# Attention scores of a graph network: destination terms spread by DMA and masked on GpSimd, instead of products on TensorE

### Which function is being tuned?

```python
# layer 0, eight heads
scores = a_src[:, :, :, None] + a_dst[:, :, None, :] + b_att[None, :, None, None]
scores = leaky_relu(scores, 0.2); scores = where(mask, scores, -1e30)
out = relu(einsum('bhij,bhjk->bhik', softmax(scores), xh))
x = layernorm(x + out)
# layers 1 to 3, one head
scores = si[:, :, None] + sj[:, None, :] + attn_b[l]
scores = leaky_relu(scores, 0.2); scores = where(mask or self, scores, -inf)
h = layernorm(x + softmax(scores) @ x) * g1 + beta1
x = layernorm(h + gelu(h @ W1 + b1) @ W2 + b2) * g2 + beta2
```

### What does the change do?

The rows of destination terms of a group are written by ScalarE to SBUF, stored to DRAM, and read back by one DMA per head that gives the same row to all 128 partitions; for a unit the four columns of destination terms are stored and read back in the same way. GpSimd adds the edges (now bf16) in place, VectorE takes the maximum from SBUF, and ScalarE's leaky step reads SBUF and writes in place. TensorE's score products, the turning of the destination terms, the splitting in a high and a low part, and the early slots' filler products (`keep_warm`) are gone. `w0` has six buffers instead of four. The loads of W1, W2 and the adjacency move into the slots of SyncE's loop.

```diff
-    RX, RS, RE0, RE1, RW, RG = 8, 4, 2, 6, 4, 4
+    RX, RS, RE0, RE1, RW, RG = 8, 4, 2, 6, 6, 4
...
+            def head_terms_out(k):
+                sp.wait_ge(s_xb_free, 3 * k + 3)
+                sp.dma_start(head_terms[k], rows0[:, :]).then_inc(s_rows_out, 16)
+            def head_terms_in(k, h):
...
+                wait(sp, s_hb, n - RW + 1)
+                sp.wait_ge(s_rows_out, 16 * (k + 1))
+                sp.dma_start(w0[:, n % RW, :], all_partitions(head_terms[k, h], NG)).then_inc(s_hd[n % RW], 16)
+            def unit_terms_through(k, l):
+                r = rank[k, l]
+                sp.wait_ge(s_sd, (r + 1) * G)
+                sp.dma_start(unit_terms[r].rearrange("(g p) -> p g", g=G), sd[:, r % 2, G:2 * G],
+                             allow_slow_non_contiguous=True)\
+                  .then_inc(s_sd_out, 16)
+                sp.wait_ge(s_sd_out, 16 * (r + 1))
+                wait(sp, s_pT, r)
+                sp.dma_start(w1[:, :], all_partitions(unit_terms[r], NG)).then_inc(s_sd_in, 16)
...
+            def head_mask(k, h):
+                n = k * H + h
+                pool.wait_ge(s_hd[n % RW], 16 * (n // RW + 1))
+                pool.wait_ge(s_edge0, k + 1)
+                pool.tensor_tensor(w0[:, n % RW, :], w0[:, n % RW, :], flat(edge0[:, k % RE0, :, :]), ALU.add)\
+                    .then_inc(s_hmask, 1)
+            def unit_mask(k, l):
+                pool.wait_ge(s_sd_in, 16 * (rank[k, l] + 1))
+                pool.wait_ge(s_edge1, k + 1)
+                pool.tensor_tensor(w1[:, :], w1[:, :], flat(edge1[:, k % RE1, :, :]), ALU.add).then_inc(s_mask, 1)
...
             def first_slot(j):          # GpSimd, early slots
+                if k is not None:
+                    head_mask(k, 0)
+                    head_mask(k, 1)
...
                 if k is not None:
                     add_heads(k, 0, EARLY[0])
+                    head_mask(k, 4)
+                    head_mask(k, 5)
                 if lk is not None:
                     inverse_root("l0", lk)
                 if k is not None:
+                    add_heads(k, 1, EARLY[1])
+                    head_mask(k, 6)
+                    head_mask(k, 7)
...
             def slot(j):                # GpSimd, later slots
                 if after:
                     inverse_root("n1", rank[after])
+                if later:
+                    unit_mask(*later)
+                for f in (2, 3):
+                    if scored(j, f):
+                        head_mask(*scored(j, f))
...
             def head_leaky(k, h):       # ScalarE
-                    ins = act.activation(w0[:, n % RW, c], score_bank(k, h)[:, c], ACT.Prelu, bias=srcs[:, k % 2, g, h:h + 1],
-                                         alpha=SLOPE)
+                    ins = act.activation(w0[:, n % RW, c], w0[:, n % RW, c], ACT.Prelu,
+                                         bias=srcs[:, k % 2, g, h:h + 1], alpha=SLOPE)
...
-            def keep_warm(bank_, n):    # TensorE
-                for _ in range(n):
-                    pe.matmul(bank_[:, :], ident_r[:, :],
-                              spread(ident_r[:, :].rearrange("p (o n) -> p o n", o=1), [P, G, P]), start=True, stop=True)
...
-            def head_scores(k, h):
...
-                pe.matmul(bank_[:, :], ident_r[:, :], edge0[:, k % RE0, :, :].rearrange("p g n -> p (g n)"),
-                          start=True, stop=False)
-                pe.matmul(bank_[:, :], spread(sel[:, h:h + 1], [KR, P]), rows0[:, :], start=False, stop=True)\
-                  .then_inc(s_hz, 1)
...
-            def turn_dst(k, l):
...
-            def scores(k, l):
...
-                pe.matmul(T[:, :], ident_b[:, :], edge1[:, k % RE1, :, :].rearrange("p g n -> p (g n)"),
-                          start=True, stop=False)
-                for g in range(G):
-                    c = slice(g * P, (g + 1) * P)
-                    mm = pe.matmul(T[:, c], spread(sel[:, g:g + 1], [KR, P]), rows1[:, :],
-                                   start=False, stop=g == G - 1)
...
             def max_and_shift(k, l):    # VectorE
-                dve.wait_ge(s_z, r + 1)
-                dve.tensor_reduce(neg_max1[:, :], T[:, :].rearrange("p (g n) -> p g n", g=G), AX_X, ALU.max,
+                dve.wait_ge(s_mask, r + 1)
+                dve.tensor_reduce(neg_max1[:, :], w1[:, :].rearrange("p (g n) -> p g n", g=G), AX_X, ALU.max,
                                   negate=True).then_inc(s_max, 1)
```

More of the change, by code:

```diff
@@ L138, in graph_network @@
         adj_in = sb("adj_in", [P, G, N], I32)
-        edge0 = sb("edge0", [P, RE0, G, N], F32R)
+        edge0 = sb("edge0", [P, RE0, G, N], BF16)
         edge1 = sb("edge1", [P, RE1, G, N], BF16)
@@ L147, in graph_network @@
         srcs = sb("srcs", [P, 2, G, H])
-        rows0 = sb("rows0", [KR, NG], F32R)
+        rows0 = sb("rows0", [H, NG])
         w0 = sb("w0", [P, RW, NG])
@@ L161, in graph_network @@
         sd_waste = sb("sd_waste", [P, 4, D], BF16)
-        rows1 = sb("rows1", [KR, P], F32R)
         w1 = sb("w1", [P, NG])
@@ L174, in graph_network @@
         rstd = {k: sb(f"rstd_{k}", [P, G]) for k in NORMS}
+        head_terms = nc.dram_tensor("head_terms", [GROUPS, H, NG], F32).ap()
+        unit_terms = nc.dram_tensor("unit_terms", [GROUPS * L, NG], F32).ap()
         def flat(ap):
@@ L190, in graph_network @@
         down_bank = [V0, V0, V1, V1]
-        def score_bank(k, h):
-            return [V0, V1][h % 2] if k < TEAM else Z
         def x_bank(k):
@@ L228, in graph_network @@
         s_hb_free = sem("heads_bank_read")
-        s_rows_hi = sem("head_rows_hi")
         s_proj = sem("projected")
@@ L234, in graph_network @@
         s_ho_free = sem("heads_out_bank_read")
-        s_hz = sem("head_scores_ready")
+        s_rows_out = sem("head_terms_stored")
+        s_hd = [sem(f"head_terms_spread{i}") for i in range(RW)]
+        s_sd_out = sem("unit_terms_stored")
+        s_sd_in = sem("unit_terms_spread")
+        s_hmask = sem("head_terms_masked")
+        s_mask = sem("unit_terms_masked")
         s_hmax = sem("head_max")
@@ L245, in graph_network @@
         s_sd = sem("src_dst_ready")
[L246 to L249, removed]
         s_max = sem("max_ready")
@@ L332, in store @@
                   .then_inc(s_out, 16)
+            def head_terms_out(k):
[3 more added lines that the diff above has]
+                n = k * H + h
+                if k == 0:
+                    sp.wait_ge(s_wp_ready, 1)
+                wait(sp, s_hb, n - RW + 1)
[10 more added lines that the diff above has]
+                sp.dma_start(w1[:, :], all_partitions(unit_terms[r], NG)).then_inc(s_sd_in, 16)
             load_x(0)
@@ L340, in _ @@
             load_x(2)
-            load_w2(0)
             load_x(3)
[L343 to L348, removed]
-            for j in range(FIRST, LAST + 1):
+            for j in range(FIRST, LAST + 1):
+                k, xk = early_of(j, 1), early_of(j, 0)
+                if k is not None:
+                    for h in range(RW, H):
+                        head_terms_in(k, h)
+                if unit(j + 2):
+                    unit_terms_through(*unit(j + 2))
+                if xk is not None:
+                    head_terms_out(xk)
+                    for h in range(0, RW):
+                        head_terms_in(xk, h)
+                if xk is not None and 2 <= xk + 1 < TEAM:
+                    load_adj(xk + 1)
+                for b in weight_blocks(j + 1):
+                    if b >= RS:
+                        load_w1(b)
+                if 0 <= j - FIRST - 1 < L:
+                    load_w2(j - FIRST - 1)
                 if heads_of(j + 1, 0) is not None:
@@ L354, in _ @@
                     store(unit(j - 2)[0])
+                if heads_of(j, 0) is not None:
+                    head_terms_out(heads_of(j, 0))
+                for f in range(FT):
+                    if scored(j + 1, f):
+                        head_terms_in(*scored(j + 1, f))
             sp.wait_ge(s_out, 16 * GROUPS)
@@ L369, in _ @@
             pool.memset(off_diag[:, :], 1.0).then_inc(s_made, 1)
-            pool.memset(f32(sel[:, :]), 0.0).then_inc(s_made, 1)
-            pool.memset(f32(rows0[:, :]), 0.0).then_inc(s_made, 1)
-            pool.memset(f32(rows1[:, :]), 0.0).then_inc(s_made, 1)
             pool.memset(xh[:, :, :, :, KH:HC], 1.0).then_inc(s_made, 1)
-            pool.wait_ge(s_made, 8)
+            pool.wait_ge(s_made, 5)
             pool.affine_select(out=off_diag[:, :], in_=off_diag[:, :], compare_op=ALU.not_equal, fill=0.0,
@@ L378, in edges @@
             def edges(k):
-                wait(pool, s_hz, (k - RE0 + 1) * H)
+                wait(pool, s_hmax, (k - RE0 + 1) * H)
                 wait(pool, s_edge1, k - RE0 + 1)
@@ L386, in self_edges @@
             def self_edges(k):
-                pool.wait_ge(s_made, 9)
+                pool.wait_ge(s_made, 6)
                 pool.wait_ge(s_edge0, k + 1)
                 if k >= RE1:
```

(88 more changed lines are left out.)

23 lines of the change are left out of this document (removed).

### What did one profiled run look like?

How to read it: one execution, slowest core, us unless ns; L and a number is a source line. 1 busy time by engine, 2 the same in 40 slices (tenths; PEclk the granted TensorE clock), 3 DMA queues, 4 the chain that set the end, 5 groups by cost and what they waited for, 6 DMA issues and landing times.

```text
span 1958.1 us, 27273 instructions
## 1 busy us (share of the span) xinstructions
PE 1828.1 (93%) x8971; PEld 1515.7 (77%) x9019; DVE 1243.2 (63%) x3745; ACT 1031.9 (53%) x2542; POOL 835.2 (43%) x1003
## 2 busy tenths in 40 slices
PE   6877699999999999999999999999999999999995
PEld 4655577887878787887888788787888788888884
DVE  4444545575657767565756778565755878667666
ACT  2544445565565566556556556556655644434431
POOL 4211213363354444344344445335436444445554
PEclk8666699999999999999999999999999999999998
DMA  5100000000000001000000001000000000000001
GB/s 212 60 17 7 11 1 1 17 1 7 1 1 17 12 12 49 17 1 6 1 1 1 28 12 49 17 1 7 1 1 1 12 12 22 1 1 1 1 1 43
DMA packets 31019, 32.30 MB, mean 16 GB/s; under 512 B 1288, under 2 KB 29216, under 8 KB 30880
## 3 DMA queue, kind: packets, MB, share of 16 engines
q1 hardware_dynamic: 29328, 27.27, 4.2%
q10 hardware_dynamic: 1424, 3.28, 0.4%
q0 software_dynamic: 128, 0.02, 0.0%
HBM read 22.17 MB, written 8.39 MB: 16 GB/s over the span
## 4 chain that ended last, share of the span: by engine, by line
PE 69%; ACT 19%; issue 6%; DVE 5%; POOL 0%; DMA 0%; ACTq 0%; POOLq 0%; DVEq 0%
PE bank L855 24%; ACT w L548 7%; PE bank L694 7%; PE bank L783 7%; PE bank L696 6%; PE bank L695 6%; PE bank L819 4%; PE bank L771 2%; ACT w L574 2%; ACT L574 2%; PE bank L828 2%; PE bank L740 2%; ACT w L538 2%; ACT L591 2%; PE bank L747 2%
## 5 line engine op out<-in xcount | busy, mean ns | idle before, releaser
L855 PE MATMUL bank<-w,gelu 128*128 128x256 f32 x3072 | 729.7, 380 | 1.2 <-DVE xs L1169 1.0
L855 PEld LDWEIGHTS bank<-w,gelu 128*128 128x128 f32 x3072 | 570.3, 190 | 88.0 <-issue 9.4
L591 ACT ACTIVATE gelu<-bank,bias 128x512 f32<-128x512 f32 x384 | 267.2, 696 | 538.1 <-PE bank L696 537.6
L694 PE MATMUL bank<-nT_hi,w_hi 128*128 128x512 f32 x768 | 361.6, 471 | 18.6 <-ACT gelu L591 17.1
L696 PE MATMUL bank<-nT_hi,w_lo 128*128 128x512 f32 x768 | 303.2, 395 | 0.0
L695 PE MATMUL bank<-nT_lo,w_hi 128*128 128x512 f32 x768 | 302.9, 394 | 0.0
L397 POOL TENSOR_TENSOR rstd_n<-vareps_n,half_neg 128x4 f32<-128x4 f32 x96 | 97.5, 1016 | 341.1 <-DVE vareps_n L1099 341.1
L405 POOL TENSOR_TENSOR xin<-xin,heads_out 128x256 f32<-128x256 f32 (+1 forms) x52 | 46.6, 896 | 455.3 <-DVE heads_out L1086 455.3
L548 ACT ACTIVATE w<-w,top,edged 128x128 f32<-128x128 f32 x512 | 205.1, 493 | 0.0
L421 POOL TENSOR_TENSOR xs<-xs,gamma 128x256 f32<-128x256 f32 x192 | 150.1, 782 | 103.2 <-PE bank L828 102.3
L783 PEld LDWEIGHTS bank<-xh,hT 128*128 128x128 f32 x1024 | 145.6, 211 | 58.2 <-ACT hT L554 34.7
(11 more groups left out here) (117 smaller groups left out, 2598.8 us busy)
## 6 DMA issues: line engine op xcount, KB each, us to landing
xin<-in_x_dram SPq DMA_DIRECT2D x16, 512.0 KB, 4.3
out_dram<-xs SPq DMA_DIRECT2D x16, 512.0 KB, 2.8
adj_in<-in_adj_dram SPq DMA_DIRECT2D x16, 256.0 KB, 3.1
xs<-in_L_gnn_W_dram SPq DMA_DIRECT2D x6, 512.0 KB, 10.5
w<-in_L_gnn_W_dram SPq DMA_DIRECT2D x3, 1024.0 KB, 8.3
attw<-in_L_gnn_attn_w_dram ACTq DMA_DIRECT2D x1, 768.0 KB, 9.4
gamma<-in_L_gnn_g_dram ACTq DMA_DIRECT2D x2, 384.0 KB, 12.5
shift<-in_L_gnn_beta_dram ACTq DMA_DIRECT2D x2, 384.0 KB, 13.3
```

The source lines that it names most:

```text
L591: act.activation(gelu[:, e % RG, :], up_bank[f % 2][:, :], ACT.Gelu, bias=bias1[:, l * FT + f:l * FT + f + 1]).then_inc(s_g, 1)
L694: pe.matmul(dst, a_hi, b_hi, start=first, stop=False)
L855: mm = pe.matmul(half(down_bank[g], g), gelu[:, e % RG, c], w2[:, l, f, :], start=f == 0 and g % 2 == 0, stop=f == FT - 1 and g % 2 == 1)
```

### How long did it take before?

| | before |
|---|---|
| time, median of 3 runs | 1959.04 us (1956.82 to 1959.08) |
| profiled execution: time / span | 1959.86 us / 1958.1 us |
| TensorE busy | 1828.1 us (93%) |
| VectorE busy | 1243.2 us (63%) |
| ScalarE busy | 1031.9 us (53%) |
| GpSimd busy | 835.2 us (43%) |
| chain that ended last | PE 69%, ACT 19%, issue 6%, DVE 5% |
| DMA moved | 32.30 MB, mean 16 GB/s |

### What did the forecast say?

The prediction took TensorE to bound the kernel behind 260 us, with engines waiting for each other in the early slots. From 1959 us it took 80 off for score products and added 15 for early slots: 1894 us, between 1852 and 1942.

### Faster or slower?

The kernel now needs 4.2% more time.

| | before | after |
|---|---|---|
| time, median | 1958.07 us (1956.82 to 1959.08, 4 runs) | 2040.66 us (2039.80 to 2043.05, 4 runs) |
| ratio to before | 1 | 1.0424, 95% interval 1.0406 to 1.0442 |
| span of the profiled execution | 1958.1 us | 2039.5 us |
| TensorE busy | 1828.1 us | 1754.0 us |
| GpSimd busy | 835.2 us | 1036.9 us |

What follows compares the result with a forecast made beforehand.

Steps and rivals of the forecast that it cites:

- TensorE bounds the kernel behind 260 us, and what leaves its order shortens a slot: Slots behind 260 us: removing score products saves 0.47 us for each of 96 heads, 0.76 for some 46 units, 80 us.
- The DMAs are issued about a slot ahead, so I count them as hidden.: Slots behind 260 us: the two DMAs in a row that come in were taken to add no time.
- I put the early slots at 15 us longer.: Early slots: fillers and scores go, 16 mask pairs of 3.3 us come, the clock may stay low; net 15 us longer.
- The fillers and the clock: Early slots: without filler products (29.2 us) the clock, 0.64 on average, may stay at 1.2 GHz; no size of its own.
- The way to slower that I named: Every slot: GpSimd's late masks hold VectorE's maximum and norms, 3 us in 46 slots, about 2030 us; slower had chance 0.11.

### Why was the prediction wrong?

I forecast 1894 us and faster with a chance of 0.86; the kernel took 2040.66 us, 4.2% more than before.

**The main cause.** The change put two DMAs in a row and a GpSimd operation between the destination terms and the score maxima, and every engine works in a fixed order, so a mask that comes late holds work that has nothing to do with scores. 66.8 of the 81 us are lost in the early slots: the first down product starts at 333.4 us instead of 266.6. With nothing changed but the order of work there (masks ahead of edges, weights and additions; a unit's terms sent ahead of the last heads' rows) it starts at 295.9 us, and the kernel took 1984.56 us. Behind the early slots, with GpSimd's mask of a unit moved behind the masks of the heads and nothing else changed, the kernel took 1985.35 us, and that stretch 1643.1 us instead of 1706.1. With both orders it took 1942.20 us, 1.0% less than the kernel before.

**"TensorE bounds the kernel behind 260 us, and what leaves its order shortens a slot", 80 us.** I had read what the score products cost, 0.47 us for a head and 0.76 us for a unit, and taken all of it off the slots, on the condition that no other engine takes TensorE's place. The condition failed: GpSimd's order, with its wait for a DMA, took that place in one slot of three. The price of the products was right where TensorE does bound: the last slots, which score one unit and no heads, went from 28.74 to 28.04 us, 0.70 us against the 0.76 that I read, and slots with two heads went from 40.69 to 39.01, 1.68 us against 0.76 + 2 x 0.47 = 1.70. But in a slot that scores heads 0 to 2 only 1.17 us of 2.17 arrived, and the twelve slots that score heads 3 to 5 became 2.6 to 5.9 us longer. In all, what is behind the early slots takes 14.6 us more than before instead of 80 less. With the heads' masks ahead of the unit's it takes 48.4 us less: so much of the 80 was there to be had with one swap.

**"The DMAs are issued about a slot ahead, so I count them as hidden."** This is the step behind that failure: the sum has the wait for the DMAs at nothing. It holds for the heads' rows (GpSimd waited 11.4 us for them in all), not for a unit's terms. They cannot be sent before VectorE has made them at the end of a slot. The store takes 9.1 us and the fetch 5.0 (medians); in one slot with heads 3 to 5 the unit's mask started 15.2 us after the store was issued (935.06 to 950.26 us), 11.9 us into the slot. GpSimd waited for these fetches 133.2 us in all. I had no price for the transfers, and a store of 2 KB looked too small to matter. The Trainium skill, DMA: Bandwidth & Descriptors, "Anatomy of one DMA — SWDGE (gpsimd) path", has a fit of 2.0 us plus the bytes over 436 GB/s for another path, DMAs that GpSimd issues, which would give an estimate of about 2.0 us; 9.1 us were measured for this store of 512 single elements issued by SyncE, and the measurement decides. The Trainium skill, DMA: Bandwidth & Descriptors, "Specifications", asks for at least 512 B in a transfer for full rate. The trace agrees in direction, as 256 KB in rows of 2 KB landed in 4.0 us; no run stores the terms in larger pieces, so that the small pieces are what makes the store slow is not shown.

**"I put the early slots at 15 us longer."** The term was mis-sized by 52 us. I counted the masks as 3.3 us a pair; they cost 2.3 us a pair, and the rest was waiting: VectorE waited 68.0 us there for masks that were behind the weights' high parts, the addition of earlier heads, or a unit's mask in front of which GpSimd stood for up to 20.5 us until its DMA landed. With these masks moved ahead, that wait of VectorE was 10.6 us, and 37.5 of the 66.8 us came back. I had seen that the masks stand behind other work, and gave it too little.

**The fillers and the clock.** I held it possible that the early slots would suffer from a clock that stays at its lower level once the filler products on TensorE are gone. The missing fillers are not what made these slots 66.8 us longer. The kernel before without its fillers took 1959.96 us, 0.3% more; its early slots grew by 2.1 us, and their granted clock, from 40 us on, was 0.64 instead of 0.67. With the fillers put back into the kernel after, its early slots shrank by 1.7 us, and the clock did not rise (0.60 with them, 0.61 without). With the order of work changed the early slots were 37.5 us shorter at a clock of 0.59. But a low clock is not free: with both orders the last 40 products ahead of the first down product took 17.27 us at a granted clock of 0.60, where they took 11.52 us at 1.00 in the kernels before and after. What a full clock in all the early slots would be worth, no run shows.

**The way to slower that I named was the right one,** GpSimd's order gating VectorE and the norms, and its time of 2030 us was close, in part by luck. It had 138 us of loss against the forecast in the later slots, 3 us in each, and 15 in the early ones; measured were some 95 us in the later slots, 72 of them in the twelve slots with heads 3 to 5, and 67 in the early ones. A chance of 0.11 was too small for a mechanism that the diff shows plainly: it puts a DMA wait into an order ahead of work that TensorE needs.

**Left open.** With both orders the early slots still end at 293.8 us, 27 us later than before. 5.8 us of that are the lower clock of the last 40 products; TensorE also still waits 62.7 us there for ScalarE's exponentials, where it waited 15.8 us before. The first slot behind the early ones takes 40.3 us instead of 33.0, and of the 80 us that were forecast behind the early slots 43 arrived. No run isolates what remains.

### What carries over to other kernels?

Taking work from the busiest engine paid only in the slots where the substitute landed in time: 0.70 us for 0.76 read in slots without heads, a loss of 4.17 us in a slot whose DMA came late. In an engine with a fixed order, put a wait for a DMA behind all work that can be done meanwhile; here, moving one GpSimd mask behind two others took 63 us off the later slots. Price a transfer before it is called hidden, and follow it from the operation that makes its input to the first one that needs its output, before the savings are added up.

### What did the runs show of the hardware that I had not expected?

- A store of 128 x 4 single elements, 2 KB, from SBUF to DRAM took 9.1 us from issue to landing (median of 48); the fetch that spreads 2 KB over 128 partitions took 4.0 us for the heads and 5.0 us for the units (medians).
- GpSimd's addition of 512 bf16 elements to 512 f32 ones on 128 partitions took 1175 ns, where a product of 256 f32 elements took 799: twice the width cost 1.5 times the time (operation and types differ too).
- A wait of 1.81 us in front of TensorE was followed by 3.6 us at a granted clock of 0.53: eight products took 3.58 us instead of 1.89, so the wait cost nearly twice its length. In the same slot of the kernel with the unit's mask moved back, a wait of 1.83 us later in the slot was followed by six up products and eight down products at the full rate.
- The same 40 products, with the same waits between them, took 11.52 us at a granted clock of 1.00 and 17.27 us at 0.60.
